# TensorE's order in attention from a table of 40 rows, with the scores placed one by one

**Profiler page.** The page is one execution under the profiler, slowest core; times in us unless marked ns, Lnnn a source line. Parts: engine busy times, 40 slices in busy tenths (PEclk is TensorE's granted clock), DMA queues, the critical chain, the costliest instruction groups (busy, mean ns, idle before and its releaser), DMA issues. The chain is left out here.

```text
span 2090.2 us, 55275 instructions
## 1 busy us (share of the span) xinstructions
PE 1914.9 (92%) x20908; PEld 886.2 (42%) x20909; DVE 1604.7 (77%) x1892; ACT 1565.0 (75%) x3285; POOL 782.3 (37%) x1140
## 2 busy tenths in 40 slices
PE   6996799999999999999999999799999979999997
PEld 3553233333333333332333333688888843333333
DVE  7775999889889998988989899444344348998983
ACT  4663488888888888888888888555455668888874
POOL 4442112131633535244262645233333444424340
PEclk9997699999999999999999999999999989999999
DMA  5884335122241413314043241556564343525242
GB/s 179 254 258 124 95 119 162 75 40 38 95 90 43 108 41 95 79 52 93 30 113 67 82 96 48 185 159 192 181 206 140 121 101 116 144 92 151 68 130 81
DMA packets 166538, 237.37 MB, mean 114 GB/s; under 512 B 22473, under 2 KB 121046, under 8 KB 166292
## 3 DMA queue, kind: packets, MB, share of 16 engines
q1 hardware_dynamic: 147652, 180.82, 33.4%
q0 software_dynamic: 13056, 33.71, 4.5%
q10 hardware_dynamic: 5584, 19.42, 2.4%
HBM read 131.36 MB, written 103.82 MB: 113 GB/s over the span
## 5 line engine op out<-in xcount | busy, mean ns | idle before, releaser
L1593 ACT ACTIVATE prob<-pS 128x512 f32<-128x512 f32 (+3 forms) x2560 | 1203.8, 534 | 221.7 <-PE pS L1662 182.5
L1392 DVE TENSOR_REDUCE part_max<-pM 128x2 f32<-128x1024 f32 (+1 forms) x1024 | 1162.2, 1187 | 123.8 <-PE pM L1634 108.9
L1683 PE MATMUL pO<-prob,v_op 128*32 128x256 f32 (+1 forms) x9216 | 712.2, 381 | 26.6 <-ACT oT_sb L1563 25.7
L1662 PE MATMUL pS<-q_op,k_op 50*128 50x512 f16 (+3 forms) x2560 | 526.2, 357 | 50.7 <-ACT prob L1593 39.6
L1634 PE MATMUL pM<-k_op,q_op 48*128 48x512 f16 (+3 forms) x2560 | 484.4, 355 | 39.8 <-DVE part_max L1392 29.5
L1662 PEld LDWEIGHTS pS<-q_op,k_op 50*128 50x128 f16 x2560 | 148.1, 93 | 554.0 <-ACT prob L1593 485.9
L1336 POOL TENSOR_SCALAR_AFFINE_SELECT prob<-prob 128x512 f32<-128x512 f32 x256 | 162.9, 639 | 506.0 <-ACT prob L1593 503.1
L1683 PEld LDWEIGHTS pO<-prob,v_op 128*32 128x32 f32 x9216 | 183.7, 108 | 335.8 <-issue 165.0
L2028 PE MATMUL pGU<-xgT,v_low 128*128 128x256 f16 x1728 | 204.5, 276 | 5.7 <-issue 3.2
L2028 PEld LDWEIGHTS pGU<-xgT,v_low 128*128 x1728 | 168.7, 99 | 37.0 <-issue 9.6
L1634 PEld LDWEIGHTS pM<-k_op,q_op 48*128 48x128 f16 x2560 | 131.5, 95 | 76.9 <-DVE part_max L1392 54.8
(11 more groups left out here) (179 smaller groups left out, 1476.0 us busy)
## 6 DMA issues: line engine op xcount, KB each, us to landing
slot_d<-clear ACTq DMA_DIRECT2D x36, 516.0 KB, 2.7
split_d<-parts SPq DMA_DIRECT2D x64, 256.0 KB, 2.6
rows<-xn_d SPq DMA_DIRECT2D x64, 256.0 KB
v_low<-y_d SPq DMA_DIRECT2D x32, 512.0 KB, 6.1
q_op<-split_d SPq DMA_DIRECT2D x96, 128.0 KB, 4.7
k_op<-split_d SPq DMA_DIRECT2D x96, 128.0 KB, 7.6
rows<-slot_d SPq DMA_DIRECT2D x36, 258.0 KB
xg<-slot_d SPq DMA_DIRECT2D x36, 258.0 KB, 3.0
```

What stands on the lines that cost most here:

```text
L1392: nc.vector.tensor_reduce(part_max[c % 2][:, :, pairs[0], qt % QT, slot], pM[bank][:, :, 0:w], AX.X, ALU.max).then_inc(bank_read[bank], 1)
L1593: nc.scalar.activation(prob[s % RING][:, h, w0:CH], pS[score_bank(GH * s + h)][:, w0:CH], ACT.Exp, scale=kappa).then_inc(exp_done, 1)
L1662: nc.tensor.matmul(pS[score_bank(GH * s + h)][:, w0:CH], k_op[u][rows, i, kt * P:(kt + 1) * P], q_op[u][rows, i, c * CH + w0:(c + 1) * CH] ...
L1683: last = nc.tensor.matmul(pO[h * VW:(h + 1) * VW, w0:w1], v_op[u][:, kt, h, :], prob[s % RING][:, h, w0:w1], start=kt == 0 and x == 0, sto ...
```

**Old kernel.**

| | before |
|---|---|
| time, median of 3 | 2093.58 us |
| span of the profiled execution | 2090.2 us |
| TensorE matmul busy | 1914.9 us (92%) |
| VectorE busy | 1604.7 us (77%) |
| ScalarE busy | 1565.0 us (75%) |
| GpSimd busy | 782.3 us (37%) |
| granted TensorE clock, mean | 0.972 |

**Task.**

```python
def attn(x, w_qkv, w_o):                      # x: (4, 2048, 256), 16 heads of 16
    q, k, v = ...                             # from x @ w_qkv
    scores = einsum('...hqd,...hkd->...hqk', q, k) / sqrt(256)
    scores = where(causal, scores, -1e30)
    out = einsum('...hqk,...hkd->...qhd', softmax(scores), v)
    return out.reshape(...) @ w_o

xn = layernorm(x)
y = x + attn(xn, w_qkv, w_o) + moe(xn, ...)   # 8 experts, top 2, width 256
```

**Change tried.** Each step's order now comes from a string of letters: S is a score (four in each row, in order of head), U the next unit, T the next shift transpose, V the next piece of the value products. Counters that run on through the rows name which unit or piece a letter is; they start at unit 37 and two pieces behind. So the pieces aren't bound to the step two before: most are of that step, some of the one or the three before. The evacuation of the output follows in ScalarE's order on the V that ends a chunk, amid the exponentials of the step, where it stood behind all four. The fold follows the last unit of a chunk. All engines read the same table. Arithmetic, tiles, banks, rings and the number of instructions of each kind stay.

```diff
-LAG = 2
+PIECES = [(x, a, b) for x, (c, kt) in enumerate(STEPS) for a, b in ((P * max(0, kt - QT * c), CH // 2), (max(P * max(0, kt - QT * c), CH // 2), CH)) if a < b]
+ROWS = [
+    "USSSUS", "USVVUSSS", "VSSUVSS", "SUVSSUS", "SSUSVUS", "SVVSUSS", "UVSSTVSUS", "SUSVSS",
+    "UVUSSVVUSS", "UVSUSSVS", "USSVUSS", "SVVSSUS", "SUSSVS", "USVVUSSUVS", "SUSVVUSS", "VUSSSUVS",
+    "SUVSSUVS", "USVSUSVS", "USVUSSVVS", "USSUSVS", "USTVSSUS", "USVVSUSS", "USVSUSS", "VSSUSVS",
+    "SSUSVS", "USSVVUSS", "USVVSUSS", "UVSSUSVVS", "SUUSSVS", "STVSSUVUS", "SVUSSVUS", "USSVVUSS",
+    "STVVSSUUS", "SVUSSVS", "USVUSSVUS", "SVVSUSS", "VUSSUVSS", "VUSSVSS", "USVSUSS", "USSVVVSS",
+]
+BEFORE = dict(unit=37, shift=2, values=-2)
...
-SPREAD = [[], [1], [1, 3], [1, 3, 4], [0, 1, 3, 4], [0, 1, 2, 3, 4], [0, 1, 1, 2, 3, 4]]
...
 ScalarE:
-                    for h in range(GH):
-                        if h == 0 and not (where == "first" and s < RING):
-                            act.wait_ge(pv_done, NSTEP * g + s - RING + 1)
-                        act.wait_ge(scores_done, GH * (NSTEP * g + s) + h + 1)
-                        nc.scalar.activation(prob[s % RING][:, h, w0:CH], ...)
                     for kind, rel, n in items(s, where):
+                        if kind == "scores":
+                            if n == 0 and not (where == "first" and s < RING):
+                                act.wait_ge(pv_done, NSTEP * g + s - RING + 1)
+                            act.wait_ge(scores_done, GH * (NSTEP * g + s) + n + 1)
+                            nc.scalar.activation(prob[s % RING][:, n, w0:CH], ...)
                         if kind == "evac":
                             evac(g + rel, n)
...
 TensorE:
                 for s in range(NSTEP):
-                    units(s, 0)
-                    scores(g, u, s, 0, where)
-                    scores(g, u, s, 1, where)
-                    units(s, 1)
-                    values_behind(s, 0)
-                    units(s, 2)
-                    scores(g, u, s, 2, where)
-                    scores(g, u, s, 3, where)
-                    units(s, 3)
-                    values_behind(s, 1)
-                    units(s, 4)
                     for kind, rel, n in items(s, where):
+                        if kind == "scores":
+                            scores(g, u, s, n, where)
+                        if kind == "unit":
+                            unit((u + rel) % 2, k + (u if rel else 0), n, *in_ring(g, "unit", rel, n, where))
                         if kind == "shift":
                             shift_transpose(g + rel, n, *in_ring(g, kind, rel, n, where))
+                        if kind == "values":
+                            values(g + rel, (u + rel) % 2, n)
```

More of the change, by code:

```diff
@@ L95 @@
 UNITS = max_units()
[L98 to L107, removed]
-    at = [[] for _ in range(NSTEP)]
[L110 to L130, removed]
+PIECES = [(x, a, b) for x, (c, kt) in enumerate(STEPS) for a, b in ((P * max(0, kt - QT * c), CH // 2), (max(P * max(0, kt - QT * c), CH // 2), CH)) if a < b]
@@ new lines, with timetable @@
+BEFORE = dict(unit=37, shift=2, values=-2)
+def timetable():
+    at = [[] for _ in range(NSTEP)]
+    unit, shift, piece = BEFORE["unit"], BEFORE["shift"], BEFORE["values"]
+    for s, row in enumerate(ROWS):
+        head = 0
+        for letter in row:
+            if letter == "S":
+                at[s].append(("scores", 0, head))
+                head += 1
+            if letter == "U":
+                rel, n = divmod(unit, len(UNITS))
+                at[s].append(("unit", rel, n))
+                if n == len(UNITS) - 1 or UNITS[n + 1][0] != UNITS[n][0]:
+                    at[s].append(("fold", rel, UNITS[n][0]))
+                unit += 1
+            if letter == "T":
+                at[s].append(("shift", *divmod(shift, NCH)))
+                shift += 1
+            if letter == "V":
+                rel, n = divmod(piece, len(PIECES))
+                at[s].append(("values", rel, n))
+                if n == len(PIECES) - 1 or STEPS[PIECES[n + 1][0]][0] != STEPS[PIECES[n][0]][0]:
+                    at[s].append(("evac", rel, STEPS[PIECES[n][0]][0]))
+                piece += 1
+        assert head == GH
+    assert (unit, shift, piece) == (BEFORE["unit"] + len(UNITS), BEFORE["shift"] + NCH, BEFORE["values"] + len(PIECES))
@@ L137 @@
 SPLIT_STEPS = [[13, 15], [17, 19], [27, 29]]
-CHUNK_STEPS = [LAG, LAG + 1, 20]
+CHUNK_STEPS = [2, 3, 20]
 BUILD_STEP = 6
@@ L1006, in last_turn @@
             return turn_of(LAST_TURN + x)
-        def units_at(s, place, where):
-            todo = [(rel, n) for kind, rel, n in items(s, where) if kind == "unit"]
-            return [x for i, x in enumerate(todo) if place == SPREAD[len(todo)][i]]
         def entry_before(g, kind, rel, n, stands, where):
@@ L1037, in last_unit @@
             return entry_before(g, "unit", rel, n, stands_at("unit", n), where)
[L1039 to L1043, removed]
         @block.sync
@@ L1588, in period @@
                         clear_rows(g * NSTEP // 2 + s // 2)
-                    for h in range(GH):
-                        if h == 0 and not (where == "first" and s < RING):
-                            act.wait_ge(pv_done, NSTEP * g + s - RING + 1)
-                        act.wait_ge(scores_done, GH * (NSTEP * g + s) + h + 1)
-                        nc.scalar.activation(prob[s % RING][:, h, w0:CH], pS[score_bank(GH * s + h)][:, w0:CH], ACT.Exp,
-                                             scale=kappa).then_inc(exp_done, 1)
-                    for kind, rel, n in items(s, where):
+                    for kind, rel, n in items(s, where):
+                        if kind == "scores":
+                            if n == 0 and not (where == "first" and s < RING):
+                                act.wait_ge(pv_done, NSTEP * g + s - RING + 1)
+                            act.wait_ge(scores_done, GH * (NSTEP * g + s) + n + 1)
+                            nc.scalar.activation(prob[s % RING][:, n, w0:CH], pS[score_bank(GH * s + n)][:, w0:CH], ACT.Exp,
+                                                 scale=kappa).then_inc(exp_done, 1)
                         if kind == "evac":
@@ L1663, in scores, with values @@
                                  q_op[u][rows, i, c * CH + w0:(c + 1) * CH], start=True, stop=True).then_inc(scores_done, 1)
-            def values(g, u, k, s, x):
+            def values(g, u, n):
+                s, w0, w1 = PIECES[n]
                 c, kt = STEPS[s]
[L1668 to L1671, removed]
+                first_piece = n == 0 or PIECES[n - 1][0] != s
+                last_piece = w1 == CH
                 if s == 0 and first_piece:
@@ L1678, in values @@
                         pe.wait_ge(exp_done, GH * (NSTEP * g + s) + GH)
-                    if kt == 0 and not (isinstance(g, int) and g == 0 and c == 0):
+                    if kt == 0 and not (g == 0 and c == 0):
                         pe.wait_ge(o_copied, NCH * g + c)
-                w0, w1 = piece
                 for h in range(GH):
                     last = nc.tensor.matmul(pO[h * VW:(h + 1) * VW, w0:w1], v_op[u][:, kt, h, :],
-                                            prob[s % RING][:, h, w0:w1], start=kt == 0 and x == 0,
-                                            stop=kt == QT * (c + 1) - 1 and x == 1,
+                                            prob[s % RING][:, h, w0:w1], start=kt == 0 and first_piece,
+                                            stop=kt == QT * (c + 1) - 1 and last_piece,
                                             tile_position=(0, h * VW))
-                if x == 1:
+                if last_piece:
                     last.then_inc(pv_done, 1)
@@ L1725, in period @@
             def period(g, u, k, where):
[L1727 to L1735, removed]
-                for s in range(NSTEP):
-                    units(s, 0)
-                    scores(g, u, s, 0, where)
-                    scores(g, u, s, 1, where)
-                    units(s, 1)
-                    values_behind(s, 0)
-                    units(s, 2)
-                    scores(g, u, s, 2, where)
-                    scores(g, u, s, 3, where)
-                    units(s, 3)
-                    values_behind(s, 1)
-                    units(s, 4)
+                for s in range(NSTEP):
                     for kind, rel, n in items(s, where):
+                        if kind == "scores":
+                            scores(g, u, s, n, where)
+                        if kind == "unit":
+                            unit((u + rel) % 2, k + (u if rel else 0), n, *in_ring(g, "unit", rel, n, where))
                         if kind == "shift":
                             shift_transpose(g + rel, n, *in_ring(g, kind, rel, n, where))
+                        if kind == "values":
+                            values(g + rel, (u + rel) % 2, n)
                     if (g, s) == COUNT_AT:
@@ L1762, in _ @@
```

(6 more changed lines are left out.)

**Estimate beforehand.** TensorE's order was taken to decide the head groups (TensorE busy 94%), the other engines mostly waiting for it. Joints 49 us less split scores 35 gave about 14; 2093.6 - 14 - 8 = 2071.6, say 2072 us, range 2043 to 2105.

**Outcome.** The edit saved 3.5% of the run time.

The kernel with the table took 2019.53 us (median of 4 runs, 2018.02 to 2020.64), against 2093.06 us for the kernel before in the same comparison: a ratio of 0.9648, 95% interval 0.9635 to 0.9662. That is 3.5% faster, or 73.5 us. The profiled execution lasted 2017.8 us.

The account below looks back on a forecast made before the run.

Parts of the forecast that it names:

- direction: Whole kernel: forecast faster by over 0.2% with chance 0.70, within 0.2% 0.09, slower 0.21.
- The joint: TensorE in the head groups: a value piece right behind another saves 0.19 us, 256 times, 49 us less work.
- the return from balance: Head groups: units come nearly evenly and ScalarE is fed singly, so a tenth of VectorE's idle time goes, 8 us.
- split scores: TensorE: about 39 of 80 score pairs a group broken, about a quarter charged, 10 x 16 x 0.22 = 35 us.
- The adverse case: Half of the broken pairs stay alone, 70 us against 49, balance returns nothing: 2114 us; slower had chance 0.21.

**Why the prediction was right in direction and wrong in size.**

The main cause of the gain is that two value pieces side by side cost TensorE less than two apart, in a kernel whose TensorE is nearly full (busy 94% of the time in the head groups). With the sixteen joined places of a group parted, and everything else of the new table kept, the kernel took 2072.6 us instead of 2019.5: 53 of the 73.5 us (44 to 61 by the intervals of the two ratios). TensorE's idle time before its value pieces, scores and units was the same in both (63.1 and 62.6 us), so the 53 us aren't waiting, and the starts of rows give a joint the same size.

**The joint, forecast at 0.19 us or 49 us in all: right.** It was read as 0.08 us on the way into a piece and 0.11 on the way out, from starts in the timeline before. After, two joined pieces hold TensorE 1.00 us where two single ones take 2 x 0.57; that is 0.14 us, and with the 0.08 on the way in 0.22 us, times 256 is 56 us, against 53 measured. The Trainium skill, page "TensorEngine Tiling (Array Packing)", section "Key Properties", says that changing the tiling mode drains TensorE; the traces agree as far as the two starts show it, since a piece (128x32 tiles) followed by another piece or by the transpose in the same tiling lets the next one in 0.11 to 0.14 us earlier than one followed by scores or units (50 or 48 rows).

**The step that failed: the return from balance, sized at 8 us, against 35 us for split scores.** Apart from the joints, the forecast expected the new order to cost 27 us: 35 us of extra work for TensorE where pairs of scores are split, less 8 us because evener units would keep VectorE busier. Measured, the new table with its joined pieces parted is 21 us faster than the kernel before (ratio 0.990, 15 to 27 us). So these two terms together were wrong by some 48 us, and had the wrong sign.

The return didn't come from units and VectorE. In that run VectorE idled 138.8 us before its large reductions, more than the 123.8 us of the kernel before. The new counts of units aren't evener (steps with two units fell from 31 to 26 of 40, those with three rose from one to three), and put into the old pattern they made the kernel 1.8% slower (2129.9 us). It was TensorE that waited less. Between the kernel before and the new table with its pieces parted, TensorE's idle time over the whole span fell by 54 us, from 175.3 to 120.9. In 450 us of head groups its waits for ScalarE (for exponentials and for the copy of the output) fell from 20.7 to 5.6 us, and those for VectorE from 4.9 us to none. The waits for ScalarE were to be seen in the kernel before: 39.6 us of TensorE's idle time before scores and 25.7 us before value pieces are put down to ScalarE on the page's lines. The forecast counted only VectorE's side.

Such a wait isn't worth its length. Copying the output earlier took away 26 us of TensorE's idle time before value pieces, and gained 2 to 4 us. Moving the single value piece of eight steps from behind the fourth score to between or ahead of the last two, with the old order elsewhere, made the kernel 15 us faster by the medians and 19 by the ratio (0.9908, interval 11 to 27 us; 2076.6 us), the 2 to 4 us for the copy included. In four of these steps a fourth score in a row no longer stands before three banks, and they went from 2.2 us to under 2.0, as they did with the new table.

53 us for the joints and 19 us for that run make 72 of 73.5. This is an agreement and no proof: the two runs start from different orders, and the second figure could as well be 11 or 27. Step by step the record doesn't settle it. TensorE idled 5.1 us in a group of the kernel before, 4.1 us of it in the twelve steps at the opening of the four chunks. With the table's pieces parted it idled 1.2 us in them; yet these twelve steps together took 28.6 us where they had taken 27.7, and the other 28 steps 59.7 us where they had taken 61.6, since pieces moved between the steps. So where in a group the 21 us come back stays open.

**The cost of split scores, forecast at 35 us: not shown.** No run splits pairs and changes nothing else. TensorE's busy time can't stand in for it: it rose 34 us from the kernel before to the table with parted pieces (1914.9 to 1949.1), but it rose to 1981.7 us when the table's scores were put back in pairs, with every pair whole. The count behind the term was low too: in the table 47 of the 80 pairs of a group have something between them, not about 39.

**The adverse case, 2114 us if half of the broken pairs stay alone: it missed where the danger lies.** How the scores stand isn't a price paid beside the joints, it decides whether the joints pay. With scores paired again and pieces still joined the kernel took 2231.7 us; with the old pairs and both pieces of each step joined, 2244.6 us, although that has twice the joints. In the latter ScalarE sat idle 0.70 us ahead of each four exponentials: a fourth score in a row waits for the first exponential to free one of three banks, then a block of 1.00 us keeps TensorE from sending the next. In these runs 30 of 56 and all 40 blocks of pieces in a group have four scores or more ahead of them; no run joins pieces with pairs whole and few scores between the blocks, so splitting as such isn't shown to be needed.

So the range (2043 to 2105) was too narrow below: the saving in TensorE's work and the shorter waits for ScalarE add up, and the forecast had netted the first against the cost of splitting and left out most of the second. That the direction was right rests on the joints, which it had right.

**What to carry to other kernels.**

Before pricing a new order on an in-order engine, go through its idle rows by step: where do they stand, which ring frees what they wait for, and how many entries in a row does the new order send against how many buffers? Joining matmuls of one tiling saved about 0.2 us at each joint here, and it is worth it only while the work for the neighbouring engine keeps flowing around the longer block; count the entries between blocks against the ring. A wait that goes from one line may come back on the next while another wait holds the same step, so look at the time of the step and not at the line.

**What the runs showed that I had not expected.**

- Two value pieces side by side go with opposite signs: in 16 places of a group, among scores laid out for them, 53 us faster; in 32 places, always behind four scores, 150 us slower.
- Removing all but 0.7 us of the 26.6 us that TensorE idled before value pieces brought 2 to 4 us, while its idle time before scores grew by 16 us.
- Four exponentials of 512 columns back to back took 2.07 us (0.52 each), where the mean of single records is 0.53 to 0.54 us and many read 0.59: ScalarE's limit in a step is a little lower than the records' mean suggests.
- The new table's counts of units, started three units later, lost 35 us in the old pattern, and yet the new table is the faster one with them.
